# Layer 0 of a two-layer transformer kernel: VectorE's gate ahead of the first maximum, TensorE's dense piece ahead of the third

## The diff under test

In VectorE's slot, the gate (or the add) of the preceding slot's dense piece comes ahead of all three maximum units instead of behind the first. In TensorE's slot, the dense piece comes ahead of the third maximum unit, and so ahead of the front pieces as well, in all slots; before, this was its place in the first 12 slots only. No instruction is added or taken away.

```diff
@@ VectorE, slot s
-                if s < HEADS:
-                    max_unit(s, 0)
                 n, c = ffn_at(s - 1)
                 if n is not None:
                     if c < NI0:
                         gate(n, c)
                     elif c % 2:
                         add(n, (c - NI0) // 2)
                 if s < HEADS:
+                    max_unit(s, 0)
                     max_unit(s, 1)
                     max_unit(s, 2)
@@ TensorE, slot s (i = s - 12)
                 if keys:
                     key_scores(i, 2)
-                if i < 0:
-                    dense(s)
+                dense(s)
                 if maxima:
                     max_scores(s, 2)
                 f = front_at(s, 1)
...
                 f = front_at(s, 3)
                 if f is not None:
                     project(f)
-                if i >= 0:
-                    dense(s)
                 if s % HKV == 0 and s and s // HKV <= STEPS:
                     transpose_max(s // HKV - 1)
```

## The computation

```python
x = L0_attn_x
xn = _layernorm(x, axis=-1)
x = x + _L0_attn_ref(xn, wq, wk, wv, wo) + _L0_ffn_ref(xn, SU_ug, SU_dp, Wscale_ug, Wscale_dp, W_up, W_gate, W_down)
...
# attention of layer 0
q, k, v = x @ wq.T, x @ wk.T, x @ wv.T        # in heads; q and k rotated
scores = jnp.einsum('bhtd,bhsd->bhts', q, k) / math.sqrt(HD) + mask
y = jnp.einsum('bhts,bhsd->bhtd', jax.nn.softmax(scores, axis=-1), v)
return y @ wo.T
# dense block of layer 0
x = fwht(x * SU_ug) / SCALE
x = _silu(x @ W_gate.T * ...) * (x @ W_up.T * ...)
x = fwht(x * SU_dp) / SCALE
return x @ W_down.T * ...
```

## Where the time went without the edit

| | before |
|---|---|
| median of 3 runs (lowest to highest) | 1122.56 us (1120.76 to 1128.84) |
| span of the profiled execution | 1126.1 us |
| PE busy over the span | 1073.2 us (95%) |
| DVE busy | 703.5 us (62%) |
| ACT busy | 656.2 us (58%) |
| PE busy, 100 to 500 us, in each 100 us | 99.43, 99.70, 98.12, 98.74 us |
| DVE busy, the same | 61.09, 61.84, 62.29, 63.44 us |
| ACT busy, the same | 52.35, 52.24, 51.90, 47.73 us |
| granted TensorE clock there | 1.00 |

### Profiler output for the unedited kernel

One profiled execution on the slowest core, in us unless ns is written; L12 is line 12 of the kernel. 1 busy time (PEld: TensorE's weight loads), 2 busy tenths in 40 slices (PEclk: granted clock), 3 DMA queues, 4 the chain that ended last, 5 costly groups with the idle time before them and its releaser, 6 DMA issues. The chain is left out here.

```text
span 1126.1 us, 25117 instructions
## 1 busy us (share of the span) xinstructions
PE 1073.2 (95%) x7605; PEld 662.0 (59%) x7606; DVE 703.5 (62%) x2445; ACT 656.2 (58%) x1339; POOL 451.0 (40%) x521
## 2 busy tenths in 40 slices
PE   6889999999999999999889889999999999999998
PEld 3466666666666656564665545555555555555566
DVE  6876666566665666762349846566566656565668
ACT  4325554545555444547444757777877787777741
POOL 4234032223122000000220057777777777777620
PEclk9899999999999999999989979999999999999999
DMA  7501030113111211102111567484657645578387
GB/s 248 113 11 33 12 64 11 33 31 54 33 32 32 44 33 23 23 2 58 38 44 32 148 141 245 149 265 138 191 173 224 206 142 182 179 230 280 105 309 294
DMA packets 81789, 129.66 MB, mean 115 GB/s; under 512 B 32884, under 2 KB 53109, under 8 KB 81142
## 3 DMA queue, kind: packets, MB, share of 16 engines
q1 hardware_dynamic: 61852, 77.13, 24.3%
q0 software_dynamic: 15360, 47.21, 13.2%
q10 hardware_dynamic: 4448, 3.72, 1.1%
HBM read 97.57 MB, written 30.05 MB: 113 GB/s over the span
## 5 line engine op out<-in xcount | busy, mean ns | idle before, releaser
L710 DVE CUSTOM_DVE_ANT_0 a_masked<-a_ps_s,a_mask 128x512 bf16<-128x512 f32 (+3 forms) x512 | 230.3, 487 | 161.5 <-PE a_ps_s L877 159.3
L623 ACT ACTIVATE a_probs<-a_ps_e 128x512 f32<-128x512 f32 (+1 forms) x384 | 187.9, 526 | 119.9 <-PE a_ps_e L898 118.6
L1930 PE MATMUL e_ps_gu<-e_w_gu,e_xT 128*64 x640 | 208.8, 470 | 2.2 <-ACT e_s_gu L1745 1.6
L1930 PE MATMUL e_ps_gu<-e_s_gu,e_xT 128*64 128x352 f32 x640 | 208.8, 470 | 0.0
L188 POOL DMA_INDIRECT yn<-rows,inv x160 | 159.2, 995 | 121.2 <-DVE inv L1456 61.8
L1706 POOL DMA_INDIRECT y<-e_y,dst x160 | 164.5, 1028 | 58.5 <-issue 28.0
L1955 PE MATMUL e_ps_y<-e_w_d,e_hT 88*64 x640 | 151.5, 379 | 0.9 <-DVE e_hT L1822 0.9
L1955 PE MATMUL e_ps_y<-e_s_d,e_hT 88*64 88x256 f32 x640 | 151.5, 379 | 0.0
L895 PE MATMUL a_ps_e<-a_qT,a_kT 75*128 75x512 bf16 (+3 forms) x512 | 140.8, 303 | 2.1 <-ACT a_probs L623 1.6
L877 PE MATMUL a_ps_s<-a_kT,a_qT 72*128 72x512 bf16 (+3 forms) x512 | 132.3, 302 | 4.5 <-DVE a_headmax L710 2.6
L1930 PEld LDWEIGHTS e_ps_gu<-e_w_gu,e_xT 128*64 128x64 f32 x640 | 81.7, 137 | 91.7 <-issue 89.1
(11 more groups left out here) (259 smaller groups left out, 1880.1 us busy)
## 6 DMA issues: line engine op xcount, KB each, us to landing
e_w_gu<-e_gu SPq DMA_DIRECT2D x64, 352.0 KB
e_w_d<-e_down SPq DMA_DIRECT2D x64, 176.0 KB
a_qT<-qk_parts SPq DMA_DIRECT2D x45, 192.0 KB
e_w_gu<-y SPq DMA_DIRECT2D x8, 768.0 KB
qk_parts<-a_stage SPq DMA_DIRECT2D x16, 256.0 KB, 2.6
qkv<-y SPq DMA_DIRECT2D x12, 256.0 KB
e_w_d<-y SPq DMA_DIRECT2D x4, 768.0 KB
yn<-rows,inv POOLq DMA_INDIRECT x160
```

Of the source, the lines that this page charges most:

```text
L623: nc.scalar.activation(probs[:, i % HKV, UCOL[u]:UCOL[u + 1]], ps_e[:, (i * 3 + u) % 2, 0:w], ACT.Exp, scale=SCALE0).then_inc(exp_done, 1)
L710: ins = V.tensor_tensor_reduce(masked[:, n % 2, c:c + w], ps_s[:, n % 2, c:c + w], mask[:, T - w:T], 1.0, -3e38, ALU.add, ALU.max, headmax ...
L1930: ins = nc.tensor.matmul(ps_gu[r * SEG:(r + 1) * SEG, j % 2, 0:2 * INTER1], xT[:, j // 2 % 2, j % 2, k * P + r * SEG:k * P + (r + 1) * SEG ...
```

## On the chip

Run time went up by 0.65%.

| | before | after |
|---|---|---|
| median | 1123.86 us (6 runs) | 1131.95 us (6 runs) |
| lowest to highest | 1120.76 to 1128.84 us | 1126.85 to 1133.84 us |
| ratio | | 1.0065, 95% interval 1.0043 to 1.0087 |
| span of the profiled execution | 1126.1 us | 1129.9 us |
| from slot 0's first maximum scores to slot 12's | 39.88 us | 37.89 us |

The change makes the kernel slower by about 8 us (medians). The last two lines are read from the starts of the 512-column maximum scores, in one profiled execution of each kernel: 7.99 us are lost in the 115 slots from 12 to 127, and 1.99 us are won in the slots ahead of them. The spans differ by 3.8 us only, since the changed kernel also reached slot 0 sooner by 0.6 us, and what follows slot 127 took 1.6 us less in its profiled execution; that of before had 3.4 us at the lower clock there, from 543.6 us on, where the other had none.

The account below looks back on a forecast made before the run. TensorE was taken to bound the slots with both attention and dense work (over 98% busy). 1122.6 - 7 (gate wait gone) + 8 (ScalarE copies delaying later slots) was read as about no change, 1123.5 us, range 1116 to 1129 us.

Parts of the forecast that it names:

- the forecast of about +1 us: Whole kernel: 1122.6 - 7 + 8, read as about no change, 1123.5 us; within 1% given 0.92.
- The gain in slots from 12 on: 18 slots with no front piece before the dense piece: TensorE's wait for hT vanishes, 0.3 to 0.45 us each, 6 to 7 us off.
- The mechanism of the loss: ScalarE's front copies delay next slots: ten behind parts, 0.9 (tanh in line) or 0.6 us, 7.5 us; x's transposes about 1.
- The strongest rival of the prediction: ScalarE's delays carry over two or three of eight slots per front round, doubling their price: some 1135 us; over 1% slower 0.05.
- the dense slots' other orders stay bound by TensorE: Dense slots apart from the gain and delay terms: TensorE still bounds them; no time was added for them.

## Looking back

### Why the prediction missed

The prediction was no change that could be told (1123.5 us in 1116 to 1129); measured were 1131.95 us, slower by 0.65%. The main cause is ScalarE's copy of the parts of q and k (1.02 us). TensorE's transposes for it were moved behind the dense piece, so the copy no longer runs under 1.7 us of dense work but stands at the head of ScalarE's in-order queue when the next slot begins, ahead of tanh, the y copy and the exponentials. With those transposes alone put back ahead of the dense piece, and all else as changed, the kernel took 1118.93 us, 13.0 us less than the changed kernel and 0.46% less than before.

That loss was forecast, 8.5 us where the trace has 9.8. What failed are terms that the sum put at nothing: 2.2 us in the dense slots (3), and 3.7 us of waits for q and of a lower clock behind one of them (4 and 5). Without these 3.7 us the slots' trace gives 4.3 us, and 1122.6 + 4.3 = 1126.9 us would lie inside the range. Two smaller things add to it. The start was 1122.6 us, the median of three runs, where six gave 1123.86. And the forecast of about +1 us is lower than its own terms: 6 to 7 us off against 7.5 and 1 us on make +1.5 to +2.5.

1. **The gain in slots from 12 on: right.** The prediction took the gate's late end for the last wait in 18 slots and priced its removal at 6 to 7 us. The trace shows 18 slots shorter by 0.33 to 0.48 us, 7.4 us together; TensorE's wait for the gate fell from 6.0 to 0.8 us in 380 us.

2. **The mechanism of the loss: right, its size too small.** It put 0.9 and 0.6 us on the slots behind a parts piece, 7.5 us for ten, and about 1 us on the slots behind the transposes of x. They measured 0.97 and 0.82 us, 8.8 us for ten, and 1.0 us. The slots with no tanh in line took a third more than it said: there too the y copy and then the transposes of y come behind the copy. The strongest rival of the prediction, delays that carry on over two or three slots, did not happen: the slot after the long one is 0.05 us longer, like all of its kind. The 1.0 us behind the transposes of x need two moves at once: x's copy delays tanh and so the gate, and the parts' transposes no longer stand between this wait and the dense piece. With the parts' transposes back and x's still behind the dense piece, these five slots took what they took before.

3. **A step that failed: "the dense slots' other orders stay bound by TensorE", taken to mean unchanged.** They are bound by it, but 41 slots with a long values piece took 0.05 us more each, 2.2 us. TensorE's first fp32 weight load of the dense piece (190 ns) used to run beside the third maximum's scores, which hold the engine for 0.11 us (from 114.44 to 114.55); now it runs beside the causal piece of the final scores, which holds it for 0.06 (from 112.94 to 113.00). The timeline of such a slot before (slot 21), then after:

```profile
114.44 0.27 PE L877 MATMUL a_ps_s<-a_kT,a_qT 72*128 72x256 bf16 x1
114.44 1.60 PEld L958 LDWEIGHTS a_ps_f<-a_xnT,a_w_gu 128*128 128x128 f32 x8
114.55 1.89 PE L958 MATMUL a_ps_f<-a_xnT,a_w_gu 128*128 128x256 f32 x8
...
116.28 0.38 PE L895 MATMUL a_ps_e<-a_qT,a_kT 75*128 75x512 bf16 x1
```

```profile
112.94 0.22 PE L897 MATMUL a_ps_e<-a_causal,a_identb 128*128 128x128 bf16 x1
112.95 1.60 PEld L957 LDWEIGHTS a_ps_f<-a_xnT,a_w_gu 128*128 128x128 f32 x8
113.00 1.94 PE L957 MATMUL a_ps_f<-a_xnT,a_w_gu 128*128 128x256 f32 x8
...
114.78 0.27 PE L876 MATMUL a_ps_s<-a_kT,a_qT 72*128 72x256 bf16 x1
```

   From the dense piece's start to the next scores it is 1.73 us before and 1.78 us after. That the load is what fills the difference is read from this, and not tried by itself. With points 1 and 2, and 0.2 us off in all other slots, that makes +4.3 us of order alone (by the unrounded starts).

4. **The step that failed with the larger price: the loads behind the copy, put at nothing.** The parts' copy is also the start of a chain through memory: store, loads of the new keys, loads of q. It now begins 1.8 us later within its slot, and q came late at the start of the second and third sequence, where it was in time before (+1.03 and +1.45 us; 0.44 less at the fourth). The chain took 15.1 to 17.2 us where q was waited for, and the lead that it has, 16.3 us before, became 15.4 us. How much of each wait is the order's and how much the scatter from one execution to the next stays open, as single executions differ both ways. With only VectorE's gate moved the parts' copy kept its place and its lead of 16.3 us, and yet there were waits of 0.53 and 0.73 us for these two loads. With only the front pieces moved behind the dense piece the lead was the shorter one, and TensorE waited 1.65 us for the first of them and not at all for the second.

5. **And the clock.** One wait for q was followed by 3.4 us at the lower clock. The busy time of the engines in the stretch before it and in the stretch itself (PE, PEld, DVE, ACT, POOL, then the granted clock) in the kernel after:

```profile
277.50:281.00 3.50, 2.20 (x19) 0.99 (x21) 2.26 (x11) 1.90 (x4) 0.00 (x0) 1.00 0.18 32
...
281.00:284.40 3.40, 3.40 (x18) 1.31 (x11) 1.48 (x8) 1.11 (x3) 0.62 (x2) 0.50 0.00 0
```

   The two slots there took 1.7 us more than before. The Trainium skill, "TensorE: Matmul & The Clock Gate", section "Terms", gives the penalty of such a stretch as about its time times one less the ratio of the clock. By that the estimate for 3.4 us at 0.50 is 1.7 us, and the trace agrees.

The five sum up for slots 12 to 127: -7.4, +8.8, +1.0, +2.2, -0.2 for the rest, +2.0 for q and +1.7 for the clock are 8.1 us by the rounded terms, where the trace has 7.99. That the medians differ by 8.1 us too is partly chance. Ahead of slot 12 the changed kernel won 2.0 us in its trace, which the prediction left out as well: 1.5 of them in slots 9 and 11, where TensorE's down piece waited up to 0.96 us for VectorE's gate or addition. And whether the waits for q and the lower clock behind them are in every run is not shown, since one run of each kernel was traced; five of the changed kernel's six took 1131.58 to 1133.84 us, and one 1126.85.

### What to carry to other kernels

Moving a long piece of TensorE's work ahead of short ones also moves what the short ones trigger: ask of each of them which in-order engine takes its result, under what that consumer's work ran before, and what stands behind it in that engine's queue. Here one order (the dense piece ahead of the third maximum, but the parts' transposes ahead of the dense piece) keeps the gain and drops the loss; the kernel took 1118.93 us with it. Slots that recur many times deserve a look at 0.05 us each, and transfers that start at a moved piece need their lead time checked against the deadline.

### What the runs showed of the hardware

In the slots of layer 0 the granted clock fell to its lower level (1.2 GHz, 0.50) four times over all six profiled executions between slots 12 and 127: once in the kernel after, twice with the front pieces behind the dense piece alone, once with only the parts back. Each time it fell 0.3 to 1.8 us behind the end of a wait of TensorE for q, of 1.28 us (clock low for 3.4 us), 1.65 us (3.4 us), 1.89 us (6.8 us) and 1.64 us (3.4 us). Waits of 1.30 us in the kernel before and 1.37 us with VectorE's half alone were not followed by one, nor were the five waits of 0.53 to 0.90 us. So a wait of TensorE can cost more than its own length, here 1.7 us more; that the one brings the other was read from the traces and not tried by itself.

The wait in the kernel after:

```profile
279.77 0.39 PE L876 MATMUL a_ps_s<-a_kT,a_qT 72*128 72x512 bf16 x1 [1.28 <-DMA a_qT<-qk_parts]
```

It ends at 279.77, and at 281.0 the clock is at its lower level.
